# One GpSimd subtraction over 1152 columns for a head's two query tiles of a round

## The chip, the cores and the metric

The kernel runs on the 8 cores of one Trainium2 chip. Nothing is exchanged between the cores; the time of a run is the device time of the slowest core, in microseconds (us). Lower is better.

## The reference

Two post-norm transformer layers on an input of 2 sequences of 1024 tokens with 128 features. Cut to what matters here:

```python
def attention_0(x, wq, wk, wv, wo):          # 16 heads of 64, causal
    q, k, v = proj(wq), proj(wk), proj(wv)
    scores = einsum('bhqd,bhkd->bhqk', q, k) * 64 ** -0.5
    probs = softmax(where(causal, scores, -inf))
    return einsum('bse,he->bsh', merge(einsum('bhqk,bhkd->bhqd', probs, v)), wo)

x = layernorm(x + attention_0(x))
x = layernorm(x + int8_linear(x))            # rows quantised, 128 x 128 weight
x = layernorm(x + attention_1(x))            # 16 heads, causal, a "ghost" term in the sum of exps
x = layernorm(x + gated_ffn(x))              # silu, two gelu layers of 512
```

## The kernel before

Each core takes one of the two sequences. In layer 0 it computes all 16 heads and all 8 query tiles of 128 tokens (every core needs every token afterwards); in layer 1 it computes only its own two query tiles. The change touches the first attention alone.

**Parts of a number.** Matrix products run on values that are split in a high part and a low part. An attention weight p (float32 in the tile `p_job`) is split in a float16 `hi` and a float16 `lo = p - hi`; both stand in a row of the tile `hl_job`, `hi` in columns 0 to 1151 and `lo` in columns 1152 to 2303. One DMA transpose turns the whole row into `pT_job`, which TensorE then multiplies with the values V (`av`).

**Rounds.** The heads go in 8 pairs and each pair in 4 rounds, so 32 rounds n = 0 to 31; in each round both heads e = 0 and 1 of the pair do the same. A round takes two query tiles for each head, a big one of 8, 7, 6 or 5 blocks of 128 keys and a little one of 1, 2, 3 or 4 (`tile_of`, `columns_of`). Their keys add up to 9 blocks, 1152 columns, in every round: the big tile's columns stand first, the little tile's behind them. `count_of(n, size, e)` numbers the four tiles of a round in the order big 0, big 1, little 0, little 1.

**The way of a tile.** TensorE makes the scores in PSUM (`big` or `small`). VectorE adds the mask, negates and takes the row's bound in one instruction (`negate`, L1111) that writes `p_job`. ScalarE takes exp from `p_job`, for a big tile twice: to `hl_job` as float16 (L977) and in place as float32 (L979); for a little tile only in place. The float16 of a little tile is made by VectorE (L1243, step "hi" of its loop). GpSimd then subtracts (L597). SP issues the transpose of a head's row (L508) once its little tile is subtracted. TensorE multiplies with V three rounds later (`values`, L800 to L802), and VectorE normalises (L1139, L1140).

**Order.** One list, PLAN, gives the order of all steps, and every engine walks through it and does its own part, in order. In round n VectorE does: `neg1` of big 0, the low parts of the next pair's q and k (or of V tiles) that fall in this round, `neg1` of big 1, then "hi" of round n-1 for heads 0 and 1, `neg1` of little 0 and little 1, `norm1h` of round n-3. GpSimd has for each round one step, "hi", with its subtractions in the order big 0, big 1, little 0, little 1. Each waits for its own exp and its own float16 part, so the big ones can start before VectorE's "hi" of that round.

**Buffers.** `p_job` has two rows for each head, so `negate` for round n may overwrite the row of round n-2 only when GpSimd has subtracted it: the wait on the semaphore `lo_pool` in `negate`, on the count of the little tile of the same head. `hl_job` and `pT_job` have three rows for each head; exp and "hi" of round n wait for the transpose of round n-3, and that transpose's successor waits for `av` of round n-3. GpSimd counts `lo_pool` up by one for each subtraction, four for a round.

Of the kernel before, what the change touches and what calls it, by code (L numbers as in the profile page):

```python
# [67 lines left out]
WIDTH = 9 * P  # L68
# [16 lines left out]
def count_of(n, size, e):  # L85

    return 4 * n + 2 * size + e + 1
# [137 lines left out]
def layers_kernel(nc, a, out):  # L225
    with ExitStack() as ctx:
# [192 lines left out]
        def hl_of(n, e):  # L419

            return hl_job[:, 3 * e + n % 3, :]
# [28 lines left out]
        def _(sp):  # L450
# [33 lines left out]
            for step in PLAN:  # L484
                if step[0] == "item":
                    _, kind, w, who, ring = step
                    c.take(kind, w, who, ring)
                    if kind == "qkw":

                        if w[0] + 4 < PAIRS:  # L490
                            sp.wait_ge(filled, c.item)
                            load_pair(w[0] + 4)
                    if kind == "wv" and w[1] == 1:

                        sp.wait_ge(filled, c.item)
                        sp.wait_ge(tops_ready, w[0] + 1)
                        load(w_vo[:, :, :], w_of[w[0]][3].rearrange("h (c e) -> h c e", c=TB), wo_in)
                    if kind == "wo" and w == (0, 1):
                        sp.wait_ge(filled, c.item)
                        load_values(1)  # L500
                elif step[0] == "hi":
                    _, n = step
                    for e in range(2):

                        sp.wait_ge(lo_pool, count_of(n, LITTLE, e))
                        if n >= 3:
                            sp.wait_ge(av_done, 2 * (n - 3) + e + 1)
                        sp.dma_start(pT_job[:, 3 * e + n % 3, :, :], hl_of(n, e), transpose=True).then_inc(turned_of(n, e), 16)  # L508
                elif step == ("heads", 0):
                    sp.wait_ge(consts, CONSTS)  # L510
                    for i, name in enumerate(("w1_s", "w2_s", "h1_s", "h2_s")):
                        load(s_col[:, i, :], a[f"L1_ffn_{name}"].rearrange("(c p) -> p c", p=P), column_w, scattered=True)

                    bq = bias[0:E].rearrange("(c u p) -> u p c", u=2, p=D)
                    for u in range(2):
                        load(bq_nat[u * D:(u + 1) * D, :, u], bq[u], column_w, scattered=True)
                elif step == ("heads_end", 0):

                    sp.wait_ge(av_done, FIRST_JOBS)
                    for i in range(2):  # L520
                        load(w_qk2[:, i, :, :], w_of[1][i].rearrange("(c p) e -> p c e", p=P), qk2_in)
                elif step[0] in ("exp2", "cast2"):

                    if step[0] == "exp2" and step[2] == 1:
                        continue
                    h, m = step[1], 0 if step[0] == "exp2" else 1
                    sp.wait_ge(pl_done, 2 * h + m + 1)
                    if h >= 3:
                        sp.wait_ge(av_done, FIRST_JOBS + 3 * (h - 3) + (2 if m == 0 else 3))
                    sp.dma_start(pT_two[:, h % 3, TURNED[m], :], hl_two[:, h % 2, BOTH[m]],  # L530
                                 transpose=True).then_inc(turned_two[m][h % 2], 16)
                elif step[0] == "norm2":

                    sp.wait_ge(x_dve, 2)
                    sp.wait_ge(x_act, 2)
                    for name, rows, cols in SIZES:
                        load(nat[name][:, :, :], a[f"L1_ffn_{name}_w"].rearrange("(r p) f -> p r f", p=P), ffn_w)
# [7 lines left out]
        @block.gpsimd  # L545
        def _(pool):
            made_here = [0]

            def ordered(ins):

                made_here[0] += 1
                ins.then_inc(consts, 1)
                pool.wait_ge(consts, made_here[0])

            ordered(nc.gpsimd.memset(ident[:, :], 0.0))
            ordered(nc.gpsimd.affine_select(out=ident[:, :], in_=ident[:, :], compare_op=ALU.not_equal, fill=1.0,
                                            base=0, pattern=[[-1, P]], channel_multiplier=1))
            ordered(nc.gpsimd.tensor_copy(ident_bf[:, :], ident[:, :]))
            ordered(nc.gpsimd.memset(tri[:, :], 0.0))
            ordered(nc.gpsimd.affine_select(out=tri[:, :], in_=tri[:, :], compare_op=ALU.is_ge, fill=MASKED,  # L560
                                            base=0, pattern=[[-1, P]], channel_multiplier=1))
            ordered(nc.gpsimd.memset(mask[:, 0:S - P], 0.0))
            ordered(nc.gpsimd.tensor_copy(mask[:, S - P:S], tri[:, :]))
            def largest(layer):

                pool.wait_ge(tops_ready, layer + 1)
                nc.gpsimd.partition_all_reduce(tops_all[:, :], tops[:, :], P,
                                               bass.bass_isa.ReduceOp.max).then_inc(tops_reduced, 1)

            largest(0)  # L570
            ordered(nc.gpsimd.memset(v_all[:, :, :, D:D + 2], 1.0))
            ordered(nc.gpsimd.memset(bq_nat[:, :, :], 0.0))
            ordered(nc.gpsimd.memset(raw(shares[:, :]), 1.0 / D))
            ordered(nc.gpsimd.memset(slot_mask[:, BANK:2 * BANK], 0.0))

            def slots():

                pool.wait_ge(small_w, 16 * 8)
                nc.gpsimd.tensor_scalar(late[:, :], flags[:, 1, :], MASKED, None, ALU.mult).then_inc(slots_made, 1)
                pool.wait_ge(slots_made, 1)  # L580
                for j in range(TB):
                    at = j * P if j < 4 else BANK + j * P
                    nc.gpsimd.tensor_scalar(slot_mask[:, at:at + P], tri[:, :], flags[:, 0, j:j + 1], late[:, j:j + 1],
                                            ALU.mult, ALU.add).then_inc(slots_made, 1)

            for step in PLAN:
                if step == ("heads_end", 0):
                    slots()
                elif step[0] == "hi":
                    n = step[1]  # L590
                    for size in (BIG, LITTLE):
                        for e in range(2):
                            columns = columns_of(n, size)

                            pool.wait_ge(exp_done, count_of(n, size, e))
                            pool.wait_ge(hi_act if size == BIG else hi_dve, 2 * n + e + 1)
                            nc.gpsimd.tensor_tensor(hl_of(n, e)[:, WIDTH + columns.start:WIDTH + columns.stop],  # L597
                                                    p_of(n, e)[:, columns], hl_of(n, e)[:, columns],
                                                    ALU.subtract).then_inc(lo_pool, 1)
                elif step[0] in ("exp2", "cast2"):  # L600
                    if step[0] == "exp2" and step[2] == 1:
                        continue
                    h, m = step[1], 0 if step[0] == "exp2" else 1

                    pool.wait_ge(exp_done, FIRST_NEGS + 2 * h + m + 1)
                    if m == 0:
                        pool.wait_ge(ph_act, h + 1)
                    else:
                        pool.wait_ge(ph_dve, h + 1)
                    nc.gpsimd.tensor_tensor(part_of(h, m, 1), probs[:, h % 2, SLOT_KEYS[m]], part_of(h, m, 0),  # L610
                                            ALU.subtract).then_inc(pl_done, 1)
                elif step[0] == "norm1":

                    pool.wait_ge(x_dve, 1)
                    pool.wait_ge(x_act, 1)
                    nc.gpsimd.tensor_tensor(x_fb[:, :, :], x_tok[:, :, :], fb_bc[:, :].unsqueeze(1).to_broadcast([P, TB, P]),
                                            ALU.add).then_inc(residual_ready, 1)
                elif step == ("scale", 1):
                    largest(1)
# [386 lines left out]
        def _(dve):  # L1006
# [94 lines left out]
            def negate(n, size, e):  # L1101
# [5 lines left out]
                dve.wait_ge(mx_done, count_of(n, size, e))  # L1107
                if n >= 2:

                    dve.wait_ge(lo_pool, count_of(n - 2, LITTLE, e))  # L1110
                nc.vector.tensor_tensor_reduce(out=p_of(n, e)[:, columns], in0=(big, small)[size][e][:, 0:keys],  # L1111
                                               in1=mask[:, S - keys:S], scale=-SCALE, scalar=-MASKED, op0=ALU.add,
                                               op1=ALU.min, accum_out=neg_max[:, e, m:m + 1]).then_inc(neg_done, 1)
# [241 lines left out]
```

## Time and profile before

| | before |
|---|---|
| median of 3 runs | 447.76 us (444.99 to 458.34) |
| profiled execution, device time | 450.74 us |
| its span, slowest core (core 7) | 448.9 us |
| GpSimd busy | 223.7 us (50%), of it 160.3 us in the 128 subtractions of L597 |
| VectorE busy | 307.6 us (69%) |
| ScalarE busy | 289.9 us (65%) |
| TensorE busy | 344.8 us (77%) |
| transposes of the first attention | 64, median 5.3 us from issue to landing |

The span goes from the first to the last instruction of the slowest core. Engines: PE is TensorE (PEld its weight loads), DVE is VectorE, ACT is ScalarE, POOL is GpSimd, SP is the engine that issues the DMAs; a q behind a name means its sequencer, which waits and issues while the engine is idle. `hl_job<-p_job,hl_job` says which tile an instruction writes and which it reads. The first attention runs from about 20 us to 246 us of the span.

### The profile page before, as it was taken

The page shows a single profiled execution, that of the slowest core. Times are in us where ns is not written, and L with a number is a line of the kernel's source. Part 1 is how long each engine was busy: PE and PEld are TensorE (multiplying, and loading weights), DVE is VectorE, ACT ScalarE, POOL GpSimd, SP SyncE. Part 2 cuts the span into 40 slices and gives each one's busy share as a digit, 9 for nine tenths or more (in the row PEclk, how much of TensorE's full clock was granted, in tenths as well). Part 3 has the DMA queues.
Part 4 walks back from the last instruction along what each step waited for, and adds up shares of the span by engine and source line. Part 5 has one row for each costly group of instructions (what it writes and reads, how often), then busy time and mean ns, then how long its engine had stood idle before and what let it go on. Part 6 is the DMA issues. An engine that isn't in the chain of part 4 may idle for free.

```text
span 448.9 us, 10428 instructions; the slowest of 8 cores (440.7 to 448.9 us)
## 1 busy us (share of the span) xinstructions
PE 344.8 (77%) x3833; PEld 277.4 (62%) x3833; DVE 307.6 (69%) x810; ACT 289.9 (65%) x426; POOL 223.7 (50%) x187
## 2 busy tenths in 40 slices
PE   3675888888888869887845997247889998869593
PEld 2543566666766657665735997135666666668593
DVE  1555699888888887986841697964677777838542
ACT  2366689898999987987930452635777666817342
POOL 2134359797878986989790002001466666720000
PEclk9868699999999998998975899558999999958798
DMA  6424279999999999999998301056379888950000
GB/s 155 120 14 107 53 127 204 214 183 223 199 209 195 184 187 196 202 213 198 213 206 159 95 0 48 1 134 170 71 123 164 140 152 154 155 130 0 0 2 12
DMA packets 214370, 59.62 MB, mean 133 GB/s; under 512 B 203696, under 2 KB 212784, under 8 KB 214320
## 3 DMA queue, kind: packets, MB, share of 16 engines
q1 hardware_dynamic: 214320, 58.96, 71.7%
q8 instruction: 31, 0.51, 0.6%
q14 instruction: 19, 0.16, 0.1%
HBM read 8.48 MB, written 0.13 MB: 19 GB/s over the span
## 4 chain that ended last, share of the span: by engine, by line
PE 31%; ACT 21%; DVE 20%; DMA 11%; issue 10%; POOL 5%; SPq 2%; DVEq 0%; POOLq 0%; ACTq 0%
DMA pT_job<-hl_job 8%; PE big L793 6%; POOL hl_job L597 5%; ACT p_job L979 4%; ACT probs L989 4%; ACT hl_two L988 4%; DVE probs L1125 3%; DVE p_job L1111 3%; ACT v_all L893 2%; ACT hl_job L977 2%; PE small L636 2%; DMA pT_two<-hl_two 2%; DVE q_lo L1021 2%; SPq L508 2%; DVE v_all L1061 2%
## 5 line engine op out<-in xcount | busy, mean ns | idle before, releaser
L597 POOL TENSOR_TENSOR hl_job<-p_job,hl_job 128x128 f16<-128x128 f32 (+7 forms) x128 | 160.3, 1287 | 51.7 <-DVE hl_job L1243 40.6
L979 ACT ACTIVATE p_job<-p_job,neg_max 128x128 f32<-128x128 f32 (+7 forms) x128 | 92.1, 765 | 0.0
L610 POOL TENSOR_TENSOR hl_two<-probs,hl_two 128x1024 f16<-128x1024 f32 (+1 forms) x32 | 52.9, 1653 | 63.6 <-ACT probs L989 32.0
L800 PE MATMUL av<-v_all,pT_job 128*128 128x65 f16 x576 | 63.9, 199 | 18.1 <-DMA pT_job<-hl_job 17.9
L800 PEld LDWEIGHTS av<-v_all,pT_job 128*128 128x128 f16 x576 | 55.0, 100 | 31.9 <-issue 30.3
L1111 DVE CUSTOM_DVE_ANT_0 p_job<-big,mask 128x1024 f32<-128x1024 f32 (+3 forms) x64 | 64.8, 1019 | 13.4 <-PE big L793 12.8
L977 ACT ACTIVATE hl_job<-p_job,neg_max 128x1024 f16<-128x1024 f32 (+3 forms) x64 | 63.1, 986 | 10.9 <-DVE neg_max L1111 6.9
L801 PE MATMUL av<-v_all,pT_job 128*128 128x64 f16 x576 | 63.8, 200 | 0.0
L802 PE MATMUL av<-v_all,pT_job 128*128 128x65 f16 x576 | 63.7, 198 | 0.0
L802 PEld LDWEIGHTS av<-v_all,pT_job 128*128 128x128 f16 x576 | 55.8, 103 | 0.0
L801 PEld LDWEIGHTS av<-v_all,pT_job 128*128 128x128 f16 x576 | 55.5, 101 | 0.1
L1061 DVE SCALAR_TENSOR_TENSOR v_all<-av,v_scale,v_all 128x512 f16<-128x512 f32 x24 | 17.5, 749 | 31.1 <-ACT v_all L893 31.1
L793 PE MATMUL small<-k_lo,q_hi 64*128 64x256 f32 (+2 forms) x64 | 13.9, 419 | 22.4 <-DVE k_lo L1021 8.3
L989 ACT ACTIVATE probs<-probs,neg_max 128x1024 f32<-128x1024 f32 (+1 forms) x32 | 29.1, 925 | 0.0
L1111 DVE CUSTOM_DVE_ANT_0 p_job<-small,mask 128x128 f32<-128x128 f32 (+3 forms) x64 | 28.6, 484 | 0.6 <-PE small L793 0.5
L1243 DVE TENSOR_REDUCE hl_job<-p_job 128x128 f16<-128x128 f32 (+3 forms) x64 | 28.0, 480 | 0.5 <-ACT p_job L979 0.5
L800 PE MATMUL av<-v_all,pT_two 128*128 128x65 f16 x192 | 22.5, 201 | 4.7 <-DVE o_second L1156 3.8
L793 PE MATMUL big<-k_lo,q_hi 64*128 64x512 f32 (+2 forms) x128 | 23.2, 444 | 3.6 <-DVE wvT_lo L1021 3.6
L800 PEld LDWEIGHTS av<-v_all,pT_two 128*128 128x128 f16 x192 | 18.3, 101 | 10.5 <-DVE o_second L1156 6.5
L793 PEld LDWEIGHTS small<-k_lo,q_hi 64*128 64x128 f32 x64 | 6.8, 186 | 26.2 <-issue 21.1
L988 ACT ACTIVATE hl_two<-probs,neg_max 128x1024 f16<-128x1024 f32 x16 | 18.4, 1152 | 7.0 <-DVE neg_max L1125 5.1
L1125 DVE CUSTOM_DVE_ANT_0 probs<-big,slot_mask 128x1024 f32<-128x1024 f32 x16 | 19.5, 1217 | 5.0 <-PE big L638 5.0
(380 smaller groups left out, 963.4 us busy)
## 6 DMA issues: line engine op xcount, KB each, us to landing
h_nat<-in_L_ffn_h_w SPq DMA_DIRECT2D x2, 1024.0 KB, 10.2
pT_job<-hl_job SPq DMA_TRANSPOSE x64, 5.3
w_qk<-in_L_attn_Wqkv_w SPq DMA_DIRECT2D x2, 512.0 KB, 6.6
w_nat<-in_L_ffn_w_w SPq DMA_DIRECT2D x3, 256.0 KB, 4.5
x_tok<-in_x SPq DMA_DIRECT2D x1, 512.0 KB, 5.4
w_qk<-in_L_attn_wq SPq DMA_DIRECT2D x8, 64.0 KB, 3.6
w_qk<-in_L_attn_wk SPq DMA_DIRECT2D x8, 64.0 KB, 5.2
w_vo<-in_L_attn_wv SPq DMA_DIRECT2D x1, 512.0 KB, 7.7
```

The source lines that it names most:

```text
L597: nc.gpsimd.tensor_tensor(hl_of(n, e)[:, WIDTH + columns.start:WIDTH + columns.stop], p_of(n, e)[:, columns], hl_of(n, e)[:, columns], ALU ...
L610: nc.gpsimd.tensor_tensor(part_of(h, m, 1), probs[:, h % 2, SLOT_KEYS[m]], part_of(h, m, 0), ALU.subtract).then_inc(pl_done, 1)
L793: last = mm((big, small)[size][e][:, lo:lo + cols], wq[side][r, m * P:(m + 1) * P], wk[side][r, lo:lo + cols], start=first, stop=final)
L800: mm(out, ph, v[:, 0:D + 1], start=start, stop=False)
L801: mm(out[:, 0:D], ph, v[:, D + 2:VW], start=False, stop=False)
L802: return mm(out, pl, v[:, 0:D + 1], start=False, stop=stop)
L977: nc.scalar.activation(hl_of(n, e)[:, columns], place, ACT.Exp, scale=-1.0, bias=bias).then_inc(hi_act, 1)
L979: nc.scalar.activation(place, place, ACT.Exp, scale=-1.0, bias=bias).then_inc(exp_done, 1)
L988: nc.scalar.activation(part_of(h, 0, 0), place, ACT.Exp, scale=-1.0, bias=bias).then_inc(ph_act, 1)
L989: nc.scalar.activation(place, place, ACT.Exp, scale=-1.0, bias=bias).then_inc(exp_done, 1)
L1111: nc.vector.tensor_tensor_reduce(out=p_of(n, e)[:, columns], in0=(big, small)[size][e][:, 0:keys], in1=mask[:, S - keys:S], scale=-SCALE, ...
L1125: nc.vector.tensor_tensor_reduce(out=probs[:, h % 2, SLOT_KEYS[m]], in0=(big, small)[m][h % 2][:, :], in1=masked, scale=-SCALE, scalar=-MA ...
```

## The change

GpSimd's four subtractions of a round become two, one for each head, over all 1152 columns. Each now waits for the exp of the little tile, for ScalarE's float16 of the big tile and for VectorE's float16 of the little tile before it starts. `lo_pool` counts two for a round, and the two places that wait for it, SP's transpose and VectorE's `negate`, count accordingly.

```diff
@@ SP, step "hi"
-                        sp.wait_ge(lo_pool, count_of(n, LITTLE, e))
+                        sp.wait_ge(lo_pool, 2 * n + e + 1)
@@ GpSimd, step "hi"
-                    for size in (BIG, LITTLE):
-                        for e in range(2):
-                            columns = columns_of(n, size)
-
-                            pool.wait_ge(exp_done, count_of(n, size, e))
-                            pool.wait_ge(hi_act if size == BIG else hi_dve, 2 * n + e + 1)
-                            nc.gpsimd.tensor_tensor(hl_of(n, e)[:, WIDTH + columns.start:WIDTH + columns.stop],
-                                                    p_of(n, e)[:, columns], hl_of(n, e)[:, columns],
-                                                    ALU.subtract).then_inc(lo_pool, 1)
+                    for e in range(2):
+
+                        pool.wait_ge(exp_done, count_of(n, LITTLE, e))
+                        pool.wait_ge(hi_act, 2 * n + e + 1)
+                        pool.wait_ge(hi_dve, 2 * n + e + 1)
+                        nc.gpsimd.tensor_tensor(hl_of(n, e)[:, WIDTH:2 * WIDTH], p_of(n, e), hl_of(n, e)[:, 0:WIDTH],
+                                                ALU.subtract).then_inc(lo_pool, 1)
@@ VectorE, negate
-                    dve.wait_ge(lo_pool, count_of(n - 2, LITTLE, e))
+                    dve.wait_ge(lo_pool, 2 * (n - 2) + e + 1)
```

## Rows read from the trace of the kernel before

**Rows 1.** Busy time by stretch: length, engines' busy us (instructions), clock, DMA share, GB/s.

```profile
66.20:230.50 164.30, 135.35 (x2052) 106.56 (x2048) 137.68 (x371) 145.78 (x203) 140.14 (x112) 0.98 1.17 200
```

**Rows 2.** GpSimd's waits: engine line waited for, us in total, times, longest us.

```profile
POOL hl_job L597 <- DVE hl_job L1243: 40.6, 19, 8.8
```

**Rows 3.** GpSimd in order of time: start, us, line, tiles, count, idle before.

```profile
51.92 4.54 POOL L597 TENSOR_TENSOR hl_job<-p_job,hl_job 128x256 f16<-128x256 f32 x4 [8.83 <-DVE hl_job L1243]
60.39 4.53 POOL L597 TENSOR_TENSOR hl_job<-p_job,hl_job 128x384 f16<-128x384 f32 x4 [3.93 <-DVE hl_job L1243]
66.17 10.99 POOL L597 TENSOR_TENSOR hl_job<-p_job,hl_job 128x512 f16<-128x512 f32 x8 [1.24 <-ACT p_job L979]
137.97 1.18 POOL L597 TENSOR_TENSOR hl_job<-p_job,hl_job 128x512 f16<-128x512 f32 x1 [1.20 <-DVE hl_job L1243]
```

**Rows 4.** SP in order of time, the transposes of the first attention.

```profile
93.32 44.58 SPq L508 DMA_TRANSPOSE pT_job<-hl_job  x16
139.18 2.41 SPq L508 DMA_TRANSPOSE pT_job<-hl_job  x1
```

**Rows 5.** The chain that ended last, at the end of the rounds: start, us, what.

```profile
230.54 2.27 POOL hl_job L597 x2
...
240.27 4.11 DMA pT_job<-hl_job
```

**Rows 6.** GpSimd's instructions by shape: count, busy us, mean ns, idle before.

```profile
L597 POOL TENSOR_TENSOR hl_job<-p_job,hl_job 128x1024 f16<-128x1024 f32 x16 | 33.9, 2141 | 7.4 <-issue 7.4
L597 POOL TENSOR_TENSOR hl_job<-p_job,hl_job 128x128 f16<-128x128 f32 x16 | 6.6, 433 | 9.1 <-DVE hl_job L1243 9.1
```

**Rows 7.** VectorE's instructions by shape, `negate` of big tiles and "hi".

```profile
L1111 DVE CUSTOM_DVE_ANT_0 p_job<-big,mask 128x1024 f32<-128x1024 f32 x16 | 19.4, 1220 | 4.7 <-PE big L793 4.6
L1111 DVE CUSTOM_DVE_ANT_0 p_job<-big,mask 128x896 f32<-128x896 f32 x16 | 17.3, 1082 | 3.0 <-PE big L793 3.0
L1111 DVE CUSTOM_DVE_ANT_0 p_job<-big,mask 128x768 f32<-128x768 f32 x16 | 15.2, 953 | 4.5 <-PE big L793 4.5
L1111 DVE CUSTOM_DVE_ANT_0 p_job<-big,mask 128x640 f32<-128x640 f32 x16 | 12.8, 820 | 1.3 <-PE big L793 0.8
L1243 DVE TENSOR_REDUCE hl_job<-p_job 128x512 f16<-128x512 f32 x16 | 10.2, 680 | 0.5 <-ACT p_job L979 0.5
L1243 DVE TENSOR_REDUCE hl_job<-p_job 128x384 f16<-128x384 f32 x16 | 8.1, 546 | 0.0
L1243 DVE TENSOR_REDUCE hl_job<-p_job 128x256 f16<-128x256 f32 x16 | 5.9, 413 | 0.0
L1243 DVE TENSOR_REDUCE hl_job<-p_job 128x128 f16<-128x128 f32 x16 | 3.8, 279 | 0.0
```

**Rows 8.** VectorE in order of time, parts of rounds 16 to 19.

```profile
136.01 1.22 DVE L1111 CUSTOM_DVE_ANT_0 p_job<-big,mask 128x1024 f32<-128x1024 f32 x1
...
137.15 1.27 DVE L1243 TENSOR_REDUCE hl_job<-p_job 128x512 f16<-128x512 f32 x2
...
139.31 1.08 DVE L1111 CUSTOM_DVE_ANT_0 p_job<-big,mask 128x896 f32<-128x896 f32 x1
...
142.45 1.08 DVE L1111 CUSTOM_DVE_ANT_0 p_job<-big,mask 128x896 f32<-128x896 f32 x1
...
149.29 0.74 DVE L1243 TENSOR_REDUCE hl_job<-p_job 128x256 f16<-128x256 f32 x2
...
152.41 0.82 DVE L1111 CUSTOM_DVE_ANT_0 p_job<-big,mask 128x640 f32<-128x640 f32 x1
```

**Rows 9.** The transposes from issue to landing, shortest, median and longest.

```profile
DMA to landing us min/median/max: 4.0/5.3/8.6
```

**Rows 10.** Busy time by stretch, the last rounds and the time behind them.

```profile
208.00:231.00 23.00, 15.98 (x262) 13.16 (x258) 15.99 (x47) 18.43 (x26) 20.17 (x17) 0.90 1.09 214
231.00:246.00 15.00, 9.66 (x162) 9.02 (x162) 1.21 (x4) 0.00 (x0) 5.55 (x11) 0.50 1.02 193
```

**Rows 11.** The page's clock of TensorE in 40 slices of 11.2 us, tenths.

```profile
PEclk9868699999999998998975899558999999958798
```

## The prediction

> **What bounds the kernel now.** I read the trace in the order in which a tile goes. First the stretch of the 28 rounds behind the start-up [rows 1]: in 164.3 us no engine is busy all the time, ScalarE with 145.8 us and GpSimd with 140.1 us come nearest, and TensorE has full clock nearly throughout (0.98). The reader should see that nothing has more than 15% to spare, so that a wait in the wrong place has little to hide in. Then GpSimd's waits [rows 2]: 40.6 us in 19 places, all for VectorE's float16 of a little tile. That is the wait which the change moves: today it stands between a head's big and little subtractions, so up to 4.3 us of work on big tiles have already been done when it begins.
>
> Then the rounds in order of time [rows 3]. The little tiles of round 2 start at 60.39 us, those of round 3 at 66.17, those of round 15 at 137.97; the last round's start at 230.54 [rows 5]. From round 3 to 31 that is 164.4 us for 28 rounds, 5.87 us each. SP's queue runs nearly without a break meanwhile: 16 transposes in 44.58 us, 2.79 each, 5.57 for a round [rows 4]. It is behind at the end: GpSimd finishes at 232.81, but the last transpose is issued at 240.27 and lands at 244.38 [rows 5]. So now the transposes set much of the pace, together with the chain of scores, `negate` and exp.
>
> **What is removed.** One of two instructions for each head and round, 64 in all. The columns stay. From 128 to 1024 columns a subtraction grows from 433 to 2141 ns [rows 6], 1.906 ns a column, which leaves 189 ns that an instruction costs by itself. 1152 columns then take 2141 + 128 x 1.906 = 2.385 us, against 2.574 for the two of today. For a round that saves 0.38 us, for the kernel 12.1 us of GpSimd. GpSimd waits for VectorE today, so none of it is a gain by itself.
>
> The trace has no subtraction of 1152 columns; 2.385 is an extension of its line by an eighth, and both ends of a fair range are close (2.36 to 2.41). The Trainium skill ("GPSIMD Engine Reference", section 3.1, Elementwise) has about 2.6 cycles an element at 1.2 GHz for a subtraction of two inputs, which speaks against the wider instruction: 2.50 us by an estimate from that page, 0.11 more for each head, and about 6 us more over the loop below. The trace's 1.906 ns is 2.29 such cycles, so the row decides.
>
> **What is moved.** A subtraction now starts when the last of its inputs is there, and that is VectorE's "hi" of the round. VectorE does "hi" of round n+1 behind `negate` of big 1 of round n+2, and this `negate` waits until GpSimd has subtracted head 1 of round n, since it overwrites that row of `p_job`. Today GpSimd fills this time with the next round's big tiles. After the change it has nothing to do there. A closed loop results, with nothing side by side:
>
> GpSimd subtracts both heads of round n; VectorE wakes; `negate` of big 1 of round n+2; "hi" of head 0 of round n+1; GpSimd wakes and subtracts round n+1.
>
> Its terms. Two subtractions: 2 x 2.385 less 0.04, since successive ones overlap by that much (two of 677 ns and two of 1653 take 4.54 us together instead of 4.66 [rows 3]): 4.73 us. The 1653 and 677 are 433 + 1.906 x 640 and 433 + 1.906 x 128. `negate` of a big tile until "hi" starts: 1.14 us for 1024 columns (136.01 to 137.15 [rows 8]), 0.08 under its mean of 1.220; so with the means of [rows 7] 1.14, 1.00, 0.87 and 0.74 for the four sizes, 3.75 together. "Hi" of head 0: 0.68, 0.55, 0.41, 0.28 [rows 7], 1.92 together. GpSimd's wake-up: the first "hi" of the pair at 137.15 ends 0.68 later at 137.83, and GpSimd starts at 137.97 [rows 3, 8], 0.14. VectorE's wake-up by GpSimd is in no row, as VectorE never waits for it today. The nearest rows: SP starts 0.03 after the subtraction that ends at 139.15 [rows 3, 4], and the 0.14 just told. I take 0.14, as that is a compute engine's; 0.03 stays as the lower end, 3 us less over 27 rounds. Four rounds, in which each size occurs once: 4 x (4.73 + 0.28) + 3.75 + 1.92 = 25.71 us, 6.43 for a round against 5.87.
>
> **The sum.** The start-up is slower than the loop (51.92 to 60.39 is one round [rows 3]), so until the little tiles of round 2 at 60.39 nothing moves. Round 2 to 3: 5.01 + 1.14 + 0.68 = 6.83, 67.22. Six times four rounds: 221.48 for round 27. Three more steps (`negate` of 896, 768 and 640, "hi" of 128, 256 and 384): 5.01 x 3 + 2.61 + 1.24 = 18.88, 240.36 for round 30. Round 31 has no `negate` ahead of its "hi" and follows at once: 245.09. Its second subtraction ends at 249.82, its transpose is issued 0.03 later and, now alone in the queue, lands as the last one does today in 4.11 us [rows 5]: 253.96 against 244.38, **9.6 us later**. What follows (normalising, the output product, layer 1) is unchanged and moves with it. The backlog of 7.5 us that SP has today at the end is gone in this sum; GpSimd's own end moves by 17.0.
>
> What could hide the loop? SP: with 5.57 us for two transposes it fits into 6.43. TensorE: the scores of round n+3 need `negate` of big 1 of round n+2; that ends 5.0 + 0.9 us after GpSimd began round n, and GpSimd frees head 0 of the next round 6.43 + 2.4 after it, so 2.9 us are left for the scores. The transposes: head 1's is issued 4.8 us after GpSimd's start and lands 5.3 later in the median, 8.6 at most [rows 9]; TensorE multiplies it ahead of the scores of round n+4, which can't start before 6.43 + 5.9 = 12.3, so 2.2 us are left in the median, and the latest would come 1.1 too late. ScalarE gets its exps further apart. The parts of q, k and V that VectorE makes between big 0 and big 1 took 142.45 - 139.31 - 1.0 = 2.1 us with their waits in a round of today, about the 2.4 between GpSimd's two ends, so they just fit. These covers are thin: if one is late the round grows, and none makes it shorter.
>
> The profiled execution took 450.74 us, 1.8 around its span of 448.9, and lies 3 us above the median of the runs, 447.76. I add to the median: 447.76 + 9.6 = 457.4, and 0.6 for covers that fail now and then: **458 us**.
>
> **The rivals.** *The loop and a falling clock.* TensorE will be idle more of each round. Where the transposes were late in the last rounds its clock has a mean of 0.90, and 0.50 behind them [rows 10]; 1.2 GHz is what 0.50 stands for. A round at a low clock (0.6 in the slice of 45 to 56 us [rows 11]) took 8.47 us [rows 3], 2.0 over the loop. Four of 28 such rounds cost 8 us: 466. Against it: the idle time comes in pieces of one or two us, and at 0.98 the clock survives such pieces today.
>
> *No change, the transposes set the pace anyway.* For it: SP's queue without breaks [rows 4]. It would hold if `negate` of big 1 came later than GpSimd's end even now, since then the wait is empty: 448 us. The point is 4.87 us (4.73 and a wake-up) from GpSimd's start. In the trace "hi" of round 15 ends at 137.83 and the `negate` that will wait comes at 142.45, 4.62 later; "hi" of round 17 ends at 149.29 + 0.41 = 149.70 and its `negate` comes at 152.41, 2.71 later [rows 8]. Both are under the point, so the wait is real.
>
> *Not slower: a gain from spread transposes.* Head 0 is now ready 2.4 us ahead of head 1, and not both at the round's end; if SP's backlog vanishes while the waits stay empty by the point above, the last landing is 230.54 + 4.73 + 0.03 + 4.11 = 239.4, 5 us earlier: 443. If also the 0.38 us came off each round, 10 us more: 433. It needs `negate` to be late in most rounds, against the two just read.
>
> **How the numbers follow.** The loop alone: 0.66. Loop and clock: 0.18. No change: 0.09. Gain: 0.07. About 2%, 9 us, is what a measurement of this kernel can tell from no change. The loop's sum lies just above it; with the lower wake-up it is under it, with covers that fail over it: of the 0.66 I give 0.46 to slower and 0.20 to within 2%. Loop and clock is all slower; no change within; of the gain 0.04 is faster. Slower 0.64, within 0.32, faster 0.04. The range: from 451.5 (the lower wake-up, 6.6 us, on the fastest run shown, 444.99), say 452, to the clock's 466, with a little over: 467. It leaves out the last two cases.
>
> **What will show it.** GpSimd has 64 subtractions of about 2.39 us in this line, and idles about 1.7 us before each round's first, put down to VectorE's "hi". `negate` of big tiles has a new wait, for GpSimd, 20 to 40 us in all. Rounds are 6.4 us apart from round 3 on. SP has gaps, and the last transpose follows GpSimd's end at once. If `negate` has no such wait, or rounds stay under 6 us, the loop is wrong; if the clock falls well under 0.98 between 66 and 240 us, the first rival is right.

## The result

The changed kernel takes 465.14 us (median of 4 runs, 463.85 to 466.15) against 448.03 us (median of the 4 runs beside it). The ratio is 1.041, 95% interval 1.036 to 1.046: slower by 4.1%. Two more times it was run, once as it is and once without a load that turned out not to matter, and the ratios were 1.041 and 1.042. In the experiments the kernel before was timed 25 times on each of two chips, with medians of 445.9 and 445.8 us, and 17 times on a third, with 447.3; 4.1% of that are 18 us. (The ratios leave out executions in which one die of the chip was disturbed, so they are not quite the quotients of the medians.)

The forecast was slower, 458 us in 452 to 467. Direction and mechanism came as told, and 465.14 lies in the range; the size is 18 us and not 10.

The groups on the page of the changed kernel, columns as in [rows 6]:

```profile
L596 POOL TENSOR_TENSOR hl_job<-p_job,hl_job 128x1152 f16<-128x1152 f32 x64 | 151.3, 2387 | 83.1 <-DVE hl_job L1241 83.1
L1109 DVE CUSTOM_DVE_ANT_0 p_job<-big,mask 128x1024 f32<-128x1024 f32 (+3 forms) x64 | 65.4, 1023 | 42.5 <-POOL hl_job L596 31.4
```

GpSimd is busy 9 us less than before with its subtractions (151.3 against 160.3) and idle 83.1 us ahead of them for VectorE's float16, twice as long as in [rows 2]. VectorE's `negate` of big tiles, which waited almost only for scores before [rows 7], now is idle 42.5 us, 31.4 of it for GpSimd. GpSimd has less to do and yet waits longer, and two engines wait for each other: that is the picture of a closed loop.

One round of it in order of time. First GpSimd, then VectorE, in the changed kernel:

```profile
78.14 4.74 POOL L596 TENSOR_TENSOR hl_job<-p_job,hl_job 128x1152 f16<-128x1152 f32 x2 [1.61 <-DVE hl_job L1241]
84.48 2.39 POOL L596 TENSOR_TENSOR hl_job<-p_job,hl_job 128x1152 f16<-128x1152 f32 x1 [1.61 <-DVE hl_job L1241]
```

```profile
80.68 0.82 DVE L1109 CUSTOM_DVE_ANT_0 p_job<-big,mask 128x640 f32<-128x640 f32 x1 [0.89 <-POOL hl_job L596]
...
81.43 1.41 DVE L1059 SCALAR_TENSOR_TENSOR v_all<-small,v_scale,v_all 128x512 f16<-128x512 f32 x2
83.02 0.82 DVE L1109 CUSTOM_DVE_ANT_0 p_job<-big,mask 128x640 f32<-128x640 f32 x1 [0.18 <-POOL hl_job L596]
...
83.77 1.01 DVE L1241 TENSOR_REDUCE hl_job<-p_job 128x384 f16<-128x384 f32 x2
```

GpSimd works from 78.14 to 82.88 (round 5). The `negate` of big 0 of round 7 had waited 0.89 us for its first half and starts at 80.68, that of big 1 waits for the second half and starts at 83.02, 0.14 after its end. "Hi" of round 6 follows at 83.77, and GpSimd starts round 6 at 84.48, after 1.61 us of idleness. Start to start that is 6.34 us.

The same stretch as in [rows 1], changed kernel (busy time in the order TensorE, its weight loads, VectorE, ScalarE, GpSimd):

```profile
66.20:230.50 164.30, 130.01 (x1876) 102.44 (x1875) 125.07 (x332) 133.67 (x185) 117.58 (x50) 0.95 0.97 181
```

In 164.3 us GpSimd does 50 subtractions of a head, 25 rounds, where it did 28; all engines are less busy, and so are the DMAs (0.97 against 1.17). No single engine became the limit; they wait for one another in turn.

### The profile page after: what moved, and what is told of

Same layout as the page of the kernel before. It is cut to its first block, busy times and chain, and to the rows that moved or that the text cites. A ratio compares the mean times of both kernels' runs of the same rounds, so it can differ in the third digit from the quotient of the medians.

```text
span 464.4 us, 10301 instructions; the slowest of 8 cores (456.5 to 464.4 us)
## 1 busy us (share of the span) xinstructions
PE 347.4 (75%) x3833; PEld 279.6 (60%) x3833; DVE 308.0 (66%) x810; ACT 291.3 (63%) x426; POOL 214.7 (46%) x123
## 4 chain that ended last, share of the span: by engine, by line
PE 25%; ACT 22%; DVE 18%; issue 17%; POOL 12%; DMA 4%; DVEq 1%; SPq 1%; POOLq 0%; ACTq 0%
POOL hl_job L596 11%; ACT p_job L977 5%; PE big L791 4%; ACT probs L987 4%; ACT hl_two L986 4%; ACT hl_job L975 3%; DMA pT_job<-hl_job 3%; DVE probs L1123 2%; ACT v_all L891 2%; DVE p_job L1109 2%; PE small L634 2%; DVE k_lo L1019 2%; ACT k_hi L891 2%; DVE hl_job L1241 2%; PE big L634 1%
## 5 line engine op out<-in xcount | busy, mean ns | idle before, releaser
L596 POOL TENSOR_TENSOR hl_job<-p_job,hl_job 128x1152 f16<-128x1152 f32 x64 | 151.3, 2387 | 83.1 <-DVE hl_job L1241 83.1
L1109 DVE CUSTOM_DVE_ANT_0 p_job<-big,mask 128x1024 f32<-128x1024 f32 (+3 forms) x64 | 65.4, 1023 | 42.5 <-POOL hl_job L596 31.4
```

The costliest lines, as they stand in the source:

```text
L596: nc.gpsimd.tensor_tensor(hl_of(n, e)[:, WIDTH:2 * WIDTH], p_of(n, e), hl_of(n, e)[:, 0:WIDTH], ALU.subtract).then_inc(lo_pool, 1)
```

## The experiments

**A later start alone: `late_split`.** Four subtractions again, in the order of heads, with the waits of the change (and the counts of `lo_pool` to match):

```diff
                         pool.wait_ge(hi_dve, 2 * n + e + 1)
-                        nc.gpsimd.tensor_tensor(hl_of(n, e)[:, WIDTH:2 * WIDTH], p_of(n, e), hl_of(n, e)[:, 0:WIDTH],
-                                                ALU.subtract).then_inc(lo_pool, 1)
+                        for size in (BIG, LITTLE):
+                            columns = columns_of(n, size)
+                            nc.gpsimd.tensor_tensor(hl_of(n, e)[:, WIDTH + columns.start:WIDTH + columns.stop],
+                                                    p_of(n, e)[:, columns], hl_of(n, e)[:, columns],
+                                                    ALU.subtract).then_inc(lo_pool, 1)
```

> The changed kernel with its two wide subtractions of a round cut again into four (big and little of head 0, then of head 1), but with the waits of the changed kernel, so none starts before VectorE's 'hi'. Theory (closed loop through the late start): the loop's subtractions grow from 4.73 to 4 instructions of 2 x 2.574 - 3 x 0.04 = 5.03 us, 0.30 a round over 28 rounds, 8 us more than the changed kernel: 473 us, GpSimd idle about as long as in the changed kernel. Rival (the wide instruction itself is what costs, for instance by holding off VectorE): with four instructions the time returns towards before, under 455 us.

Measured: 472.97 us, ratio 1.062 (1.052 to 1.071). GpSimd's wider instruction is not what costs: without it the kernel is 8 us slower still, as the loop's sum says. Its waits, engine line waited for, us in total, times, longest:

```profile
POOL hl_job L598 <- DVE hl_job L1244: 80.9, 31, 18.9
DVE p_job L1112 <- POOL hl_job L598: 39.5, 46, 1.6
```

GpSimd idles as long as in the changed kernel (83.1), VectorE waits longer for it (31.4 before). Merging the instructions has thus saved 8 us; making them wait for the last input has cost 27.

**The loop opened at VectorE: `hi0_early`.** The changed kernel with "hi" in two steps, head 0's between the two big `negate` (in part; behind the last round both steps stand next to each other):

```diff
-        steps += [("neg1", n, BIG, 0)] + [("rest",) + s[1:] for s in items] + [("neg1", n, BIG, 1)]
+        steps += [("neg1", n, BIG, 0)] + ([("hi0", n - 1)] if n else []) + [("rest",) + s[1:] for s in items] + [("neg1", n, BIG, 1)]
@@ VectorE
-                    for e in range(2):
+                    for e in ((0,) if kind == "hi0" else (1,)):
```

> The changed kernel, but VectorE makes the 'hi' of head 0 between the two big negates (ahead of the low parts of q, k, V) and only head 1's behind the second. Theory: head 0's subtraction no longer stands behind the negate that waits for head 1's, so GpSimd works on head 0 meanwhile and the loop opens (2.39 + 0.14 + 0.94 + 0.48 + 0.14 = 4.1 us a round for head 1 alone, under the 5.9 of before): 444 to 453 us, GpSimd idle under 45 us. Rival (the loss is the later start of the transposes or VectorE's longer chain, not the loop): 456 us or more.

Measured: 444.91 us, ratio 0.995 (0.991 to 1.000). The whole loss is gone with the same wide subtractions. GpSimd's waits:

```profile
POOL hl_job L596 <- DVE hl_job L1241: 56.8, 43, 13.9
```

More waits but shorter ones, and 56.8 us in all, above the 45 that I gave. No idle time of `negate` is put down to GpSimd any more.

Once more with more executions, as it might beat both kernels:

> The changed kernel with 'hi' of head 0 between the big negates once more, with more rounds to narrow its interval against before. If the gain is real: ratio 0.993 to 0.999, under 1 with its whole interval. If it was a matter of the chip: the interval holds 1.

Measured: 445.74 us against 447.34, ratio 0.997 (0.994 to 1.001). The interval holds 1. The version is at most half a per cent better than the kernel before; that it is better is not shown.

**The loop opened at the buffer: `three_rows`.** The changed kernel with a third row of `p_job` for each head (in part; the space behind it moves along):

```diff
-        p_job = sb("p_job", [P, 4, WIDTH], F32, rows)
+        p_job = sb("p_job", [P, 6, WIDTH], F32, rows)
-            return p_job[:, 2 * e + n % 2, :]
+            return p_job[:, 3 * e + n % 3, :]
-                if n >= 2:
-                    dve.wait_ge(lo_pool, 2 * (n - 2) + e + 1)
+                if n >= 3:
+                    dve.wait_ge(lo_pool, 2 * (n - 3) + e + 1)
```

> The changed kernel with three rows of p_job for each head, so that negate waits for the subtraction of round n-3, a round earlier than in the changed kernel. Theory: the wait is always met, no negate of a big tile waits for GpSimd, the loop is gone: 442 to 452 us. Rival (the subtraction's start behind VectorE's 'hi' is enough to make transposes and the products with V late): 456 us or more, with TensorE waiting for transposes.

Measured: 450.00 us, ratio 1.011 (1.007 to 1.014). 14 us are back (3.0% of 446). VectorE's waits:

```profile
DVE l_inv L1137 <- PE av L800: 18.3, 7, 5.7
DVE p_job L1109 <- PE big L791: 12.9, 18, 2.6
```

`negate` waits for scores again and not for GpSimd, and the time lies within the theory's range. But 4 to 5 us of loss stay, and the interval leaves 1 out: the loop is most of the loss and not all of it.

**The loop shortened: `narrow640`.**

```diff
-                        nc.gpsimd.tensor_tensor(hl_of(n, e)[:, WIDTH:2 * WIDTH], p_of(n, e), hl_of(n, e)[:, 0:WIDTH],
-                                                ALU.subtract).then_inc(lo_pool, 1)
+                        cols = WIDTH if n < 3 else 5 * P
+                        nc.gpsimd.tensor_tensor(hl_of(n, e)[:, WIDTH:WIDTH + cols], p_of(n, e)[:, 0:cols],
+                                                hl_of(n, e)[:, 0:cols], ALU.subtract).then_inc(lo_pool, 1)
```

> The changed kernel whose subtractions cover all 1152 columns only in rounds 0 to 2 and the first 640 from round 3 on (the other low parts keep the values of earlier rounds). Order and waits are those of the changed kernel. Theory (the loop's length decides): 2 x 1.405 - 0.04 = 2.77 us of subtraction, 2.77 + 0.28 + 0.94 + 0.48 = 4.5 us a round, under the 5.9 that the scores, negate and exp take: 440 to 450 us, and no negate waits for GpSimd. Rival (a subtraction that starts behind 'hi' is late whatever its length): 456 us or more.

Measured: 449.74 us, ratio 1.008 (1.005 to 1.011). With the order and the waits of the change, but a loop of 4.5 us, the loss falls from 4.1% to 0.8%. So it is the length of the loop against 5.9 us that decides most of it, with a remainder of about 4 us as in `three_rows`. "No `negate` waits for GpSimd" was nearly met:

```profile
DVE p_job L1110 <- POOL hl_job L597: 1.8, 7, 0.5
```

**Half of the early start: `head_order`.** The kernel before, its four subtractions in the order of heads:

```diff
-                    for size in (BIG, LITTLE):
-                        for e in range(2):
+                    for e in range(2):
+                        for size in (BIG, LITTLE):
```

(with the counts of `lo_pool` to match).

> The kernel before with its four subtractions, each with its own waits, but in the order big 0, little 0, big 1, little 1. Theory: the first big one still runs ahead of 'hi'; behind 'hi' come little 0, big 1 and little 1, on average 0.80 + 2.57 - 0.08 = 3.3 us, so the loop is 3.3 + 0.28 + 0.94 + 0.48 = 5.0 us, under the 5.9 of a round: 443 to 452 us. Rival (it is the order by heads that costs, as it gives up half of the early start): 455 to 460 us.

Measured: 446.71 us, ratio 1.003 (1.000 to 1.006). One big tile ahead of "hi" is enough. The loop is there but short: VectorE waits for GpSimd 3 us in all,

```profile
DVE p_job L1111 <- POOL hl_job L597: 3.0, 5, 0.7
```

**Whose gain is it: `before_hi0_early` and `hi0_three`.** The order of `hi0_early` in the kernel before, and both remedies together:

> The kernel before (four subtractions, big ones ahead) with VectorE's 'hi' of head 0 between the two big negates. If the gain of the changed kernel with this order over before came from VectorE's order, this gains the same: 442 to 446 us. If it came from the saved instructions and the heads' subtractions ending apart, this stays at before: 445 to 449 us, slower than the changed kernel with this order by 0.5% or so.

> The changed kernel with both remedies: 'hi' of head 0 between the big negates, and three rows of p_job. If the loop is already open with the first remedy, the second adds nothing: 441 to 447 us, within 0.5% of the first remedy alone. If part of the loop were left (head 1's), it would gain 3 us or more on it.

Measured: 445.73 us, ratio 0.998 (0.994 to 1.001), and 445.65 us, 0.998 (0.995 to 1.002). All three versions with head 0's "hi" ahead lie within 0.3% of one another on their chips, with intervals that overlap. A second remedy adds nothing, as expected of an open loop. `hi0_three` differs from `three_rows` in the place of head 0's "hi" alone, and the 4 us that stayed there are gone. Whether there is a gain of 0.2 to 0.5% over the kernel before, and whether the saved instructions or VectorE's order bring it, can't be told.

**Where the rest of the size comes from: `after_again` and `no_load7`.** The changed kernel a second time, and without one of SP's loads:

> The changed kernel once more, on the same chip as the others. Theory of the size (the loop as summed, plus rounds in which a cover is late and a last pair of transposes that is not alone in the queue): 463 to 467 us; most cores take 184.7 to 186.5 us from round 2 to round 31, as summed, and one or two cores 2 to 5 us more, other ones than the first time or in other rounds. Rival (something steady that the sum lacks): every core is 2 us or more over the sum in every group of four rounds.

```diff
-                        if w[0] + 4 < PAIRS:
+                        if w[0] + 4 < PAIRS - 1:
@@ TensorE, the same pair's weights
-                    pe.wait_ge(qk_in[p % 4], 32 * (p // 4 + 1))
+                    pe.wait_ge(qk_in[p % 4], 32 * (min(p, PAIRS - 2) // 4 + 1 if p % 4 != 3 else 1))
```

> The changed kernel without SP's load of the eighth pair's q and k weights (its heads are computed with the fourth pair's, so their numbers are wrong); SP issues this load ahead of round 7's transposes, and in the changed kernel round 8 is 1.0 us over the sum on 7 of 8 cores in the first profile and on all in the second. Theory (that load holds up the transposes of round 7, and their products with V come late): round 8 falls from 7.35 to 6.35 us on most cores, the kernel's time by about 1 us: 462 to 465. Rival (the excess comes from the order of work in round 8 itself, with or without the load): round 8 stays at 7.35 us.

Measured: 464.40 us, ratio 1.041 (1.036 to 1.047), and 464.19 us, 1.042 (1.036 to 1.048). In the second profile four rounds take 25.9 us on every core, where nothing disturbs them, against 25.71 in the sum. The theory of `after_again` met the time and missed the cores: none of them takes 184.7 to 186.5 us from round 2 to round 31, all take 187.5 to 189.3. There is a steady part, as its rival has it, but of 0.2 us in four rounds, not 2. And round 8 has 7.35 us on all eight cores, in the first profile on five of eight (the expectation of `no_load7` says seven). The load is not the reason: without it round 8 still has 7.35 us on six of eight cores. On the other two it has 6.35, and what sets them apart is TensorE's clock: of the 24 cores of these three profiles, the 19 with 7.35 us have a stretch of low clock in the first 4 us of the round, and the five with 6.35 have none in it. Busy time by stretch, columns as in [rows 1], core 0 of `after_again` and core 2 of `no_load7`, ahead of round 8's `negate`, around it and, for the first, behind it:

```profile
84.00:96.50 12.50, 9.22 (x149) 7.38 (x146) 10.01 (x27) 10.25 (x15) 8.81 (x4) 1.00 1.01 196
96.50:103.50 7.00, 6.26 (x63) 4.63 (x60) 4.59 (x14) 5.39 (x9) 4.74 (x2) 0.76 0.91 199
103.50:110.00 6.50, 5.60 (x82) 4.30 (x83) 5.49 (x15) 5.87 (x9) 4.74 (x2) 1.00 0.64 144
```

```profile
85.00:97.50 12.50, 9.54 (x150) 7.42 (x146) 10.03 (x27) 10.27 (x15) 9.42 (x4) 1.00 1.10 183
97.50:104.50 7.00, 5.71 (x84) 4.66 (x84) 5.48 (x16) 6.54 (x10) 4.79 (x3) 1.00 0.89 160
```

A granted clock of 0.76 over 7.0 us is half speed (1.2 GHz) for 3.4 us of them. Just then TensorE makes the scores and the next pair's q. The same matmul of this q, in order of time, on the core with the low clock and on the other:

```profile
99.21 0.63 PE L635 MATMUL small<-xT_hi,qkT_lo 128*128 128x512 f32 x1
```

```profile
100.88 0.39 PE L635 MATMUL small<-xT_hi,qkT_lo 128*128 128x512 f32 x1
```

VectorE then gets the q late between its two big `negate`, and head 1's comes late, by 1.0 us over the whole round. Between 62 and 215 us the eight cores have 16 and 20 such low stretches in the two profiles of the changed kernel, one to three each, against 9, none to two each, in that of the kernel before. Ahead of round 8 TensorE was busy 9.22 of 12.5 us where the clock then fell and 9.54 where it did not; the rows don't show more of what decides it.

## Why the prediction was right or wrong

**Right.** *The loop.* Every term of it was met within 0.03 us: 2387 ns for the subtraction (2.385 in the sum), 4.74 for two (4.73), 0.14 for VectorE's wake-up, which no row of before showed. "GpSimd idles about 1.7 us before each round" came as 1.61, "20 to 40 us" of new waits of `negate` as 31.4. `late_split` adds 8 us where the sum adds 8; opening the loop in three ways (order, buffer, length) returns 14 to 20 us where 18 were lost. Beside the loop, GpSimd's busy time fell by 9.0 us and not by 12.1, as the four subtractions of before had overlapped more often than two do; and in [rows 1] VectorE has 16% and TensorE 18% to spare, not at most 15%. The sum needs neither. *GpSimd's speed.* The Trainium skill ("GPSIMD Engine Reference", section 3.1, Elementwise — side-by-side cycle accounting) has about 2.6 cycles an element for an instruction with two inputs, an estimated 2.50 us here. The trace's 2.387 lies 4% under that and on the line drawn through [rows 6], so the measurement decides. *The rival of no change* is out: the transposes stood without breaks before [rows 4], and yet the loop took over. The reader should note how little that row proved: a queue without breaks is a sign of pace, not of a limit, as its instructions have no fixed length. SP's own time for a transpose, shortest, median and longest in ns, in the kernel before and, further apart, in the changed one:

```profile
L508 SPq DMA_TRANSPOSE pT_job<-hl_job x64: 1964/2454/5931, 39.0 to 240.3; - x64
```

```profile
L508 SPq DMA_TRANSPOSE pT_job<-hl_job x64: 1946/2216/4463, 39.3 to 256.0; - x64
```

From issue to landing the transposes took 5.3 us in the median [rows 9] and now:

```profile
DMA to landing us min/median/max: 4.0/4.4/8.0
```

**Wrong: the step from the sum to the predicted time.** The sum was made at the profiled execution, 450.74 us, and gave 460.3; I then carried its 9.6 us over to the median of before and said 458. But the loop does not add a number of us to whatever before takes. It sets an end of its own. From the little tiles of round 2 to those of round 31 the eight cores of before's profile take 163 to 173 us: 163 to 169 the four with none or one of the low stretches of TensorE's clock counted above, 170 to 173 the four with two. The cores of the changed kernel take 186 to 191 in the first profile and 187.5 to 189.3 in the second. So an execution of before that ends early loses more than one that ends late, and the one that was profiled ended late: it lies 5 us above the 445.8 of the later runs. Taking 458 for 460.3 is 2.3 us of the 7.1 that the forecast fell short, and the 5 us are most of the difference between a change of 10 and one of 18.

**Wrong in size: the covers and the tail.** The rest is 460.3 against 464 to 465.

- Four rounds: 25.71 in the sum, 25.9 measured. GpSimd starts 0.17 us after "hi" on average and not 0.14, and "hi" follows `negate` 0.01 to 0.02 later than in the sum. Seven times 0.2 is 1.4 us.
- The rival of the falling clock came true in part. I gave it four rounds of 2 us, or nothing. It is one to three stretches for a core, mostly of 3.4 us at 1.2 GHz. In the second profile a round with one is up to 1.3 us longer, in all 1.4 on four cores (their 187.5 us are 2.8 over the sum, with the 1.4 above) and 2.0 to 3.3 on the others. In the first profile a stretch of 6.8 us goes with a round of core 6 that is 4.7 us longer.
- The cover that I had called 1.1 us too late at worst failed once: on core 7 of the first profile, its slowest, a transpose of round 7 took 8.0 us to land and round 9 is 1.0 us longer, without a low clock. In the chain that ended last:

```profile
97.52 7.99 DMA pT_job<-hl_job
```

- The last transpose. The sum had it alone in the queue, landing 4.14 us after GpSimd's end. It lands 4.9 to 6.2 after it in the second profile and 4.9 to 7.3 in the first. The end of the chain that ended last, core 7 of the first profile of the changed kernel, shows why:

```profile
248.88 4.70 POOL hl_job L596 x2
253.58 2.33 SPq L508
...
256.01 4.09 DMA pT_job<-hl_job
```

SP is still issuing head 0's transpose when GpSimd ends at 253.58 and comes to head 1's 2.4 us later. Rounds 30 and 31 are only 4.7 us apart, as the sum itself had it; two transposes fit into a round of 6.43 us, but on this core not into 4.7. On others SP issues the last one at once, and it takes 5 to 6 us to land and not 4.1 (5.05 on core 5 of the second profile). [Rows 5] showed the same wait, and I had taken it away too early.

The start-up differs between executions too: on the slowest core of both profiles the subtractions of round 2 begin at 58.6 us, 1.8 earlier than the 60.39 of the sum. So 460.3 - 1.8 + 2.8 + 1.0 = 462.3 for the second profile, whose execution took 462.33 us, and 460.3 - 1.8 + 5.6 + 2.4 = 466.5 for the first, which took 466.15. The sum's start was thus 1.8 us too late and hid that much of what its rounds and its tail lacked.

**Open.** With the loop open at the buffer or by its length about 4 us of loss remain, and with head 0's "hi" ahead they don't, with a third row (`hi0_three`) or without. The late start thus costs something by itself. Part of it goes with the clock: between 62 and 215 us the eight cores of `three_rows` have 15 low stretches, those of `hi0_early` and `hi0_three` 4 each; and from the end of round 2's subtractions to that of round 31's the three cores of `three_rows` with three stretches take 169.9 to 170.6 us, the two with a single one of 3.4 us 167.4 and 168.0. How much is left for later transposes is not told apart.

## What to carry to other kernels

Before merging two instructions, ask for each of their inputs when it comes and what the engine did in the meantime: 0.38 us of saved overhead in a round cost an early start worth about 1 us in a round (the 27 us of `late_split` over 28 rounds), since it closed a loop between two engines that a double buffer ties together. Such a loop can be summed from the rows of the kernel before, term by term, and the remedy is read off the sum: move one step out of the loop, or give the buffer a third row. And when a change puts a loop in charge, predict the absolute time from the loop's length, not a shift on the median.

## What the runs showed of the hardware

VectorE starts 0.14 us after the GpSimd subtraction that it waits for ends (82.88 to 83.02 above), about as long as the other way round (0.14 in [rows 3, 8], 0.17 on average in the changed kernel); SP in [rows 3, 4] needed 0.03. And TensorE's clock fell for stretches of 3.4 us in rounds with waits of one to two us, where I had expected it to hold: in the stretch of [rows 1] it averages 0.95 with the change against 0.98 before on the slowest core, and 0.96 against 0.98 over all eight.
